# A vision-transformer block on one core: x loaded, reordered and transposed per token tile of eight images instead of per colour and half of the images

## The edit

A load of x now covers one tile: eight images x 3 colours x 4 patch rows on 96 partitions, in three descriptors (one for each colour, 32 partitions). Reordering works on 96 partitions, and a tile is transposed in two groups of four, 96 columns each, both through PSUM bank 0. ScalarE makes all copies of 384 columns. Two tiles are loaded ahead of the weights, tile 0 is transposed ahead of the loop, and iteration i transposes tile i + 1. In the weight means and the bias of the attention, bank 0 gives way to bank 1.

The diff, without renamed views and dropped names:

```diff
@@ -65,7 +65,8 @@
         cst = sb("cst", [P, 4])
 
 
-        x_in = sb("x_in", [P, HALVES, CH, PATCH * IMG])
+        XP = NI * CH * GRID
+        x_in = sb("x_in", [P, TILES, PATCH * IMG])
         tokw_a, tokw_b = sb("tokw_a", [P, PIX]), sb("tokw_b", [DR, PIX])
         tokwT = sb("tokwT", [P, KC, D])
         tokb_bc, tlnw_bc, tlnb_bc = sb("tokb_bc", [P, D]), sb("tlnw_bc", [P, D]), sb("tlnb_bc", [P, D])
@@ -92,7 +93,7 @@
         wsc = sb("wsc", [P, 8])
 
 
-        xT = sb("xT", [P, HALVES, KC, TPH * P])
+        xT = sb("xT", [P, TILES, 2, GRID * XP])
         x_re = sb("x_re", [P, 2, PATCH * IMG])
         y = sb("y", [P, TILES, D])
         h = sb("h", [P, TILES, D + 2])
@@ -167,22 +168,22 @@
 
         @block.sync
         def _(sp):
-            def load_x(g, ch):
-                src = x[g * IPH:(g + 1) * IPH, ch].rearrange("n (a b) w -> n a (b w)", a=GRID)
-                sp.dma_start(x_in[:, g, ch, :], src).then_inc(l_x[g][ch], 16)
-
-            load_x(0, 0)
+            def load_x(t):
+                for c_ in range(CH):
+                    src = x[t * NI:(t + 1) * NI, c_].rearrange("n (a b) w -> n a (b w)", a=GRID)
+                    sp.dma_start(x_in[c_ * NI * GRID:(c_ + 1) * NI * GRID, t, :], src).then_inc(l_x[t], 16)
+
+            load_x(0)
             sp.dma_start(tokw_a[:], tok_w[0:P, :]).then_inc(l_tokw[0], 16)
-            load_x(0, 1)
-            load_x(0, 2)
+            load_x(1)
             for dst, src in ((lnb_col[:, 0:1], ln_b[0:P]), (lnb_col[0:DR, 1:2], ln_b[P:D]),
                              (lnw_col[:, 0:1], ln_w[0:P]), (lnw_col[0:DR, 1:2], ln_w[P:D])):
                 sp.dma_start(dst, column(src)).then_inc(l_col, 16)
             sp.dma_start(bq_row[DR:DR + 1, :], bqkv.rearrange("(o d) -> o d", o=1)).then_inc(l_col, 16)
             sp.dma_start(wq_a[:], wqkv[0:P, :]).then_inc(l_wq, 16)
             sp.dma_start(wq_b[0:DR, :], wqkv[P:D, :]).then_inc(l_wq, 16)
-            for ch in range(CH):
-                load_x(1, ch)
+            for t in range(2, TILES):
+                load_x(t)
 
             for dst, src in ((mnw_col, mn_w), (mnb_col, mn_b)):
                 for r in range(P // DH):
@@ -326,19 +327,18 @@
             a.dma_start(tokw_b[:], tok_w[P:D, :]).then_inc(l_tokw[1], 16)
             a.dma_start(tokb_bc[:], tok_b.partition_broadcast(P)).then_inc(l_tokb, 16)
 
-            def x_evac(g, k):
-
-                act.wait_ge(s["xt"], g * KC + k + 1)
-                a.copy(xT[:, g, k, :].rearrange("p (n w) -> p w n", w=GRID),
-                       ps[:, k % 2, :].rearrange("p (w n) -> p w n", w=GRID)).then_inc(s["xt_act"], 1)
+            def x_evac(t, f):
+
+                act.wait_ge(s["xt"], 2 * t + f + 1)
+                a.copy(xT[:, t, f, :].rearrange("p (n w) -> p w n", w=GRID),
+                       ps[:, 0, 0:GRID * XP].rearrange("p (w n) -> p w n", w=GRID)).then_inc(s["xt_act"], 1)
 
             x_evac(0, 0)
+            x_evac(0, 1)
             act.wait_ge(s["wT"], 1)
             for i in range(3):
                 ins = a.copy(tokwT[:, 2 * i:2 * i + 2, :], ps[:, 5 + i, 0:2 * D].rearrange("p (a d) -> p a d", a=2))
             ins.then_inc(s["wT_evac"], 1)
-            for k in range(2, KC, 2):
-                x_evac(0, k)
 
             def h_evac(t):
                 act.wait_ge(s["hT_mm"], t + 1)
@@ -380,8 +380,9 @@
             for i in range(TILES + 2):
                 if 0 <= i - 2:
                     h_evac(i - 2)
-                for k in half_chunks(i):
-                    x_evac(1, k)
+                if i + 1 < TILES:
+                    x_evac(i + 1, 0)
+                    x_evac(i + 1, 1)
                 if i == TILES + 1:
                     weight_evac(0)
                 if 0 <= i - 2:
@@ -542,27 +543,17 @@
             v.memset(ones_mat[:], 1.0)
             v.memset(ps[:, 4, 0:2 * P], 0.0).then_inc(s["pre"], 1)
 
-            def x_evac(g, k):
-                dve.wait_ge(s["xt"], g * KC + k + 1)
-                v.tensor_copy(xT[:, g, k, :].rearrange("p (n w) -> p w n", w=GRID),
-                              ps[:, k % 2, :].rearrange("p (w n) -> p w n", w=GRID)).then_inc(s["xt_dve"], 1)
-
-            def x_order(g, ch):
-
-                dve.wait_ge(l_x[g][ch], 16)
-                n = g * CH + ch
-                if n >= 2:
-                    dve.wait_ge(s["xt"], 2 * (n - 1))
-                v.tensor_copy(x_re[:, n % 2, :].rearrange("p (w a b) -> p w a b", w=GRID, b=PATCH),
-                              x_in[:, g, ch, :].rearrange("p (a w b) -> p w a b", w=GRID,
-                                                          b=PATCH)).then_inc(s["x_re"], 1)
-
-            x_order(0, 0)
-            x_evac(0, 1)
-            x_order(0, 1)
-            x_order(0, 2)
-            x_evac(0, 3)
-            x_evac(0, 5)
+            def x_order(t):
+
+                dve.wait_ge(l_x[t], 16 * CH)
+                if t >= 2:
+                    dve.wait_ge(s["xt"], 2 * (t - 1))
+                v.tensor_copy(x_re[0:XP, t % 2, :].rearrange("p (w a b) -> p w a b", w=GRID, b=PATCH),
+                              x_in[0:XP, t, :].rearrange("p (a w b) -> p w a b", w=GRID,
+                                                         b=PATCH)).then_inc(s["x_re"], 1)
+
+            x_order(0)
+            x_order(1)
 
             W2 = 3 * D // 2
 
@@ -646,7 +637,7 @@
             def weight_mean(i, count):
                 dve.wait_ge(s["abs_mm"], i + 1)
                 o = 4 * i
-                link(v.tensor_scalar(wsc[:, o:o + 1], ps[:, i, 0:1], 1.0 / count, EPS_Q, ALU.mult, ALU.max))
+                link(v.tensor_scalar(wsc[:, o:o + 1], ps[:, 1, 0:1], 1.0 / count, EPS_Q, ALU.mult, ALU.max))
                 v.tensor_scalar(wsc[:, o + 2:o + 3], wsc[:, o:o + 1], 1.0 / 127.0, None, ALU.mult)
                 v.reciprocal(wsc[:, o + 1:o + 2], wsc[:, o:o + 1]).then_inc(s["wsc"], 1)
 
@@ -682,8 +673,8 @@
                 if i < TILES:
                     token_stats(i)
                     token_norm(i)
-                if i < CH:
-                    x_order(1, i)
+                if i + 2 < TILES:
+                    x_order(i + 2)
                 if i == 0:
                     centre_columns()
                 if i == 1:
@@ -693,7 +684,7 @@
                 if i == 6:
                     dve.wait_ge(s["mnb_mm"], 1)
                     dve.wait_ge(l_bproj, 16)
-                    v.tensor_tensor(attnb_bc[:], ps[:, 0, 0:D], bproj_bc[:], ALU.add).then_inc(s["attnb"], 1)
+                    v.tensor_tensor(attnb_bc[:], ps[:, 1, 0:D], bproj_bc[:], ALU.add).then_inc(s["attnb"], 1)
                 if 0 <= i - 2:
                     features(i - 2)
                 if i == 3:
@@ -963,22 +954,20 @@
             m = nc.tensor
             pe.wait_ge(s["const"], 1)
 
-            def x_turn(g, k):
-
-                n = g * KC + k
-                pe.wait_ge(s["x_re"], n // 2 + 1)
-                if g == 1 and k >= 2:
-                    pe.wait_ge(s["xt_act"], KC // 2 + k - 1)
-                elif n >= 2:
-                    pe.wait_ge((s["xt_act"], s["xt_dve"])[k % 2], (n - 2) // 2 + 1)
-                v = x_re[:, (n // 2) % 2, :]
+            def x_turn(t, f):
+
+                n = 2 * t + f
+                if f == 0:
+                    pe.wait_ge(s["x_re"], t + 1)
+                if n >= 1:
+                    pe.wait_ge(s["xt_act"], n)
+                v = x_re[0:XP, t % 2, :]
                 for wp in range(GRID):
-                    ins = m.transpose(ps[:, k % 2, wp * P:(wp + 1) * P],
-                                      v[:, (2 * wp + k % 2) * P:(2 * wp + k % 2 + 1) * P], ident[:])
+                    ins = m.transpose(ps[:, 0, wp * XP:(wp + 1) * XP],
+                                      v[:, (2 * wp + f) * P:(2 * wp + f + 1) * P], ident[0:XP, 0:XP])
                 ins.then_inc(s["xt"], 1)
 
             x_turn(0, 0)
-            x_turn(0, 1)
             for i in range(2):
                 pe.wait_ge(l_tokw[i], 16)
             for k in range(KC):
@@ -986,8 +975,7 @@
                 m.transpose(o[:, 0:P], tokw_a[:, k * P:(k + 1) * P], ident[:])
                 ins = m.transpose(o[:, P:D], tokw_b[:, k * P:(k + 1) * P], ident[0:DR, 0:DR])
             ins.then_inc(s["wT"], 1)
-            for k in range(2, KC):
-                x_turn(0, k)
+            x_turn(0, 1)
 
 
             W2 = 3 * D // 2
@@ -1009,15 +997,12 @@
                 ins.then_inc(s["colsum"], 1)
 
             def embed(t):
-                g, o = t // TPH, (t % TPH) * P
-                if t == TPH:
-                    pe.wait_ge(s["xt_act"], KC // 2 + KC)
+                pe.wait_ge(s["xt_act"], 2 * (t + 1))
                 if t >= 2:
                     pe.wait_ge(s["y_var"], t - 1)
                 for k in range(KC):
-                    if t == 0:
-                        pe.wait_ge((s["xt_act"], s["xt_dve"])[k % 2], k // 2 + 1)
```

(31 more changed lines are left out.)

## The computation

```python
def _patchify(x):
    N, C, H, W = x.shape
    x = x.reshape(N, C, H // P, P, W // P, P)
    x = x.transpose(0, 2, 4, 1, 3, 5)
    return x.reshape(N, H // P * (W // P), C * P * P)
...
patches = _patchify(x)
y = jnp.einsum('nsi,oi->nso', patches, W) + b
...
return (y - mu) / jnp.sqrt(var + EPS) * ln_w + ln_b
...
h = _L0_tok_ref(x, ...)
h = _layernorm(h + _L0_attn_ref(h, ...))
h = _layernorm(h + _L0_ffn_ref(h, ...))
```

## The kernel as it stood

| | before |
|---|---|
| time, median of 3 executions | 164.56 us |
| the three executions | 159.78, 164.76, 164.56 us |
| span of the profiled execution, first to last instruction | 162.1 us |
| mean granted TensorE clock, share of full | 0.935 |
| PE (TensorE) busy | 136.3 us (84%) |
| DVE (VectorE) busy | 120.4 us (74%) |
| ACT (ScalarE) busy | 85.3 us (53%) |
| POOL (GpSimd) busy | 83.0 us (51%) |

### Its profile

The page is one execution under the profiler, slowest core; times in us unless marked ns, Lnnn a source line. Parts: engine busy times, 40 slices in busy tenths (PEclk is TensorE's granted clock), DMA queues, the critical chain, the costliest instruction groups (busy, mean ns, idle before and its releaser), DMA issues.

```text
span 162.1 us, 2692 instructions
## 1 busy us (share of the span) xinstructions
PE 136.3 (84%) x777; PEld 86.2 (53%) x782; DVE 120.4 (74%) x392; ACT 85.3 (53%) x179; POOL 83.0 (51%) x116
## 2 busy tenths in 40 slices
PE   0498999799999978998997999999999778987460
PEld 0347358688888934665454655555545534433330
DVE  2144379877888779965865789988989895898953
ACT  3105201747224362396537746759586964679530
POOL 7300018767677637970014535547486693456621
PEclk9999999999999999999999999999999995569655
DMA  4999369400000000000000000000000000000021
GB/s 115 225 343 307 115 90 287 102 0 0 0 2 4 0 0 0 0 2 0 0 4 2 0 0 4 0 0 4 0 2 0 6 0 0 0 26 24 24 73 49
DMA packets 6111, 7.34 MB, mean 45 GB/s; under 512 B 1745, under 2 KB 4593, under 8 KB 6098
## 3 DMA queue, kind: packets, MB, share of 16 engines
q1 hardware_dynamic: 5778, 6.69, 14.2%
q0 software_dynamic: 96, 0.20, 0.8%
q10 hardware_dynamic: 224, 0.30, 0.8%
HBM read 6.39 MB, written 0.79 MB: 44 GB/s over the span
## 4 chain that ended last, share of the span: by engine, by line
PE 46%; DVE 26%; issue 9%; ACT 8%; DMA 4%; POOL 3%; SPq 0%; POOLq 0%; DVEq 0%; ACTq 0%
PE ps L1167 12%; DMA tokw_a<-in_L_tok_W_dram 4%; PE ps L1186 3%; PE ps L1220 3%; POOL st L241 2%; DVE qk L634 2%; ACT xT L414 2%; PE ps L1262 2%; PE ps L1272 2%; PE ps L1219 2%; PE ps L1241 2%; DVE wabs L643 2%; DVE e_qk L632 2%; PE ps L1199 2%; DVE st L612 2%
## 5 line engine op out<-in xcount | busy, mean ns | idle before, releaser
L265 POOL TENSOR_TENSOR RO<-VO,neg_half 128x12 f32<-128x12 f32 x8 | 18.4, 2298 | 24.9 <-DVE VO L807 24.9
L1167 PE MATMUL ps<-xT,x_in 128*128 128x512 f32 x48 | 25.0, 612 | 1.9 <-ACT xT L414 1.9
L332 ACT COPY xT<-ps 128x512 f32<-128x512 f32 x9 | 9.3, 1100 | 18.6 <-PE ps L976 18.6
L752 DVE TENSOR_TENSOR xT<-ps,mask 128x512 f32<-128x512 f32 x24 | 16.4, 685 | 3.5 <-PE ps L1167 3.1
L1020 PE MATMUL ps<-tokwT,xT 128*128 128x192 f32 x96 | 17.1, 328 | 0.0
L414 ACT COPY xT<-ps 32x384 f32<-32x384 f32 x32 | 15.0, 468 | 3.6 <-PE ps L1129 2.8
L1020 PEld LDWEIGHTS ps<-tokwT,xT 128*128 128x128 f32 x96 | 15.4, 190 | 0.9 <-issue 0.9
L278 POOL TENSOR_TENSOR x_in<-x_in,gout_bc 128x512 f32<-128x512 f32 x8 | 10.2, 1269 | 9.6 <-ACT x_in L468 7.6
L241 POOL TENSOR_TENSOR st<-st,neg_half 128x1 f32<-128x1 f32 x8 | 4.3, 542 | 20.3 <-DVE st L614 20.3
L976 PE MATMUL ps<-ident,x_re 128*128 128x128 f32 x48 | 9.0, 349 | 6.7 <-DVE x_re L556 6.2
L353 ACT ACTIVATE e_qk<-ps,cst,h 128x384 f32<-128x384 f32 x8 | 5.3, 668 | 15.3 <-PE ps L1045 15.3
(11 more groups left out here) (201 smaller groups left out, 354.2 us busy)
## 6 DMA issues: line engine op xcount, KB each, us to landing
x_in<-in_x_dram SPq DMA_DIRECT2D x6, 512.0 KB, 7.1
win_s<-in_L_ffn_w_in_dram SPq DMA_DIRECT2D x1, 768.0 KB, 8.1
out_dram<-y SPq DMA_DIRECT2D x8, 96.0 KB, 1.6
tokw_a<-in_L_tok_W_dram SPq DMA_DIRECT2D x1, 384.0 KB, 6.8
wq_a<-in_L_attn_Wqkv_dram SPq DMA_DIRECT2D x1, 288.0 KB, 3.8
wout_a<-in_L_ffn_w_out_dram SPq DMA_DIRECT2D x1, 256.0 KB, 6.4
gout_bc<-in_L_ffn_g_out_dram SPq DMA_DIRECT2D x1, 256.0 KB, 5.0
tokw_b<-in_L_tok_W_dram ACTq DMA_DIRECT2D x1, 192.0 KB, 3.5
```

Source lines behind the costliest of these rows:

```text
L265: g.tensor_tensor(RO[:, t % 2, :], VO[:, t % 2, :], neg_half[:], ALU.pow).then_inc(s["ro"], 1)
L332: a.copy(xT[:, g, k, :].rearrange("p (n w) -> p w n", w=GRID), ps[:, k % 2, :].rearrange("p (w n) -> p w n", w=GRID)).then_inc(s["xt_act"], 1)
L752: v.tensor_tensor(pT[:, t % 2, cc * 4 * P:(cc + 1) * 4 * P].rearrange("p (j n) -> p j n", j=4), ps[:, (0, 1, 0)[cc], :].rearrange("p (j n) ...
L1167: m.matmul(ps[:, bank, :], kT[:, t % 2, cc * P:(cc + 1) * P], qB[:, t % 2, cc * 4 * P:(cc + 1) * 4 * P], start=True, stop=True).then_inc(s ...
```

## Forecast, written ahead of the run

TensorE, waiting on one PSUM bank, was to set 6.1 us an iteration, bringing tile 7 to VectorE about 7.5 us later; 164.6 + 7.5 gave about 172. Predicted: 171.5 us, range 166.5 to 177.

## Measured

Slower: a run takes 10.3% more time than it did.

| | before | after |
|---|---|---|
| times of the comparison | 159.78 to 164.76 us, median 162.31 | 175.62 to 180.14 us, median 177.43 |
| ratio, 95% interval | | 1.103 [1.094, 1.113] |
| span of the profiled execution | 162.1 us | 173.5 us (its own time 175.62) |
| PE, DVE, ACT busy | 136.3, 120.4, 85.3 us | 135.9, 120.2, 89.4 us |
| VectorE starts on tile 0, 1, 3, 7 | 22.12, 27.12, 37.62, 58.37 us | 26.19, 34.94, 46.17, 72.37 us |

The change makes the kernel 10% slower. The ratio compares undisturbed executions alone, which for the kernel before are those near 160 us; in the execution behind the profile before, the granted clock fell at 134 us already, which is why the two spans differ by only 11.4 us.

A forecast was written before the change was run, and what follows sets the result against it.

The forecast's parts named there:

- The loop: First-stage iterations: both transpose groups share one PSUM bank, so TensorE alone needs 6.1 us each; VectorE stays below that.
- The start: Ahead of the loop: little gain, 0.5 us taken off; embedding of tile 1 starts near 27.0 us.
- The loads: At the start: x's descriptors were counted only as delaying wq's load, by three descriptors of 0.63 us each.
- wq's load: At the start: issued three descriptors later (0.63 us each), and the bias product needs it.
- Between tile 1 and tile 2: First iteration of the loop: embedding of tile 1 starts near 27.0 us, that of tile 2 near 32.
- A slip in the sum: End of the first stage: embedding of tile 7 near 64.5 us, VectorE has it at 66 instead of 58.37.
- The reference time: Whole kernel: 7.5 us later, added to 164.6, gives about 172 us.
- Carrying on: Stages behind the first: they depend on the last tile and move whole, by about 7.5 us.

## Looking back

### Why the prediction was wrong

The direction was right and the size was not: +7 us were forecast, the comparison says some 16.5.

- **The loop, seen rightly.** It was said that both transpose groups of a tile go through one PSUM bank, so that the in-order TensorE waits for the copy in between, and that this makes an iteration 6.1 us. Measured were 5.95 to 6.13 for a plain one, with 0.93 us of idle between the groups, and from the embedding of tile 2 to that of tile 7 32.3 us where 32.5 were forecast. It was also said that VectorE with its extra reorderings stays below TensorE. It does: with all reorderings left out, VectorE still needed 25.86 us from tile 3 to tile 7, against 26.20 in the changed kernel.
- **The start, mis-sized: this is the step that failed.** The prediction took 0.5 us off the head and put the embedding of tile 1 at 27.0 us. It came at 31.62, so 4.6 us were missing. The first transposes of tile 1, right ahead of it, started at 28.61 us, where the kernel before started this embedding at 24.87: 3.7 us later instead of 0.5 sooner. The other 0.4 us are in the two groups and two copies themselves, 3.0 us and not 2.6. Two things are behind the late start, and neither was priced:
  - *The loads.* Three narrow pieces were costed as a delay of wq's load (0.63 us each), not as a delay of tile 0 itself. The three pieces of tile 0 took 2.34 us to issue, against 0.65 for the first load before, and such pieces moved 208 GB/s at a DMA share of 0.51, where loads over 128 partitions moved 241 to 398 at 0.95 to 1.01. Reordering of tile 0 began at 9.34 us instead of 5.36. With one load of 96 partitions per tile it began at 4.50, and VectorE had tile 0 3.8 us sooner. How much of it is the issuing and how much the share of the engines, that run doesn't separate: its loads had a share of 1.01 and moved 247 GB/s.
  - *TensorE's rate.* TensorE was at the lower of its rates until about 26 us; before, it had left it at about 17.9. From the start of the four products with wq to VectorE's start on tile 0 it took 8.21 us instead of 5.22: 3.0 of the 4.07 us that VectorE was late at tile 0. The other 1.08 is the later start of the products (17.98 against 16.90). Why the lower rate lasted stays open. It isn't the late beginning or the 2.1 us of idle ahead of the products alone: with four tiles transposed ahead of the loop TensorE began at 6.18 us and had no pause over 0.3 us, and the embedding of tile 0 still took 4.21 us. With TensorE kept busy from 1.94 us on, the first product ran at the full rate (0.65 us) and the following ones, behind that idle time, did not.
- **Between tile 1 and tile 2, mis-sized too.** The gaps of the transpose-copy-transpose chain were counted as idle time alone, and tile 2 was put 5 us behind tile 1; it came 6.34 us behind. Behind the gaps the granted clock fell to 0.50 (33 to 36 us), and the embedding of tile 1 took 3.27 us, not 2.22. Such gaps are not always followed by a fall: with TensorE kept busy from the start, the same two gaps were followed by an embedding of 2.22 us.
- **A slip in the sum.** An embedding from 64.5 us that takes 2.12 gives VectorE tile 7 at 66.6 us, not at 66.
- **wq's load, beside the point.** It was expected three descriptors later, but it was issued at 8.61 us instead of 9.29; the products with it waited for ScalarE's copy of tokwT, which ended at 17.83. That copy had its input at about 15.0 us and began at 16.55, since ScalarE's program now copies the second group of tile 0 ahead of it.
- **The reference time.** The 7.5 us were added to 164.6, while the comparison goes by executions of the kernel before near 160. That made the miss in the ratio larger than the one in the absolute time: 171.5 was forecast and 177.4 measured.
- **Carrying on.** That the later stages move whole was right: VectorE was 14.0 us late at the last tile, and 14.0 us late at the first masked scores (89.14 against 75.11).

The main cause of the measured loss, as far as it is shown, is the serial handling of x, tile by tile, with nothing to overlap it: loads in three narrow pieces that delay the first tile, and in every iteration transpose, copy, transpose through one bank while TensorE waits. Repairing these two (one load per tile, two banks) brought the ratio to the kernel before from 1.103 [1.094, 1.113] down to 1.055 [1.039, 1.070], about half of the loss, in a form that has the last tile at 65.40 us. The loads alone brought it to 1.069 [1.056, 1.082]. The banks alone gave 1.089 and 1.095 in two forms, with intervals that overlap that of the changed kernel. Where VectorE takes up the last tile, each alone took back some 3 us of the 14.0 (69.45 us with the loads, 69.54 with the banks, 72.37 changed), and both together, with the small weight products set later, 8.3 (64.07). This second form took 172.5 us against 177.4; behind the loop it gave 3.4 us back, with the granted clock at 0.50 from 74 to 80 us.

The other half of the loss is not shown by any run. Of the 5.7 us that stay at the last tile with both repairs, 2.1 us lie between tile 0 and tile 1, where the embedding of tile 1 still waits for both copies, and 3.3 us from tile 3 on. There VectorE has three reorderings of 0.69 us that it didn't have before, which makes 2.1, and the displaced weight products add waits (2.09 us on TensorE in one place). That split of the 3.3 is argued from rows and wasn't tested. The lower rate at the start stayed in every one of the edited kernels (embedding of tile 0 in 3.35 to 4.21 us instead of 2.22): with both repairs the products with wq began at 13.99 us, 2.9 sooner than in the kernel before, and yet VectorE had tile 0 at 22.41 us, 0.3 later than there. Moving tiles 1 to 3 out of the loop again brought nothing in time (172.2 us): it cost 3.4 us ahead of the loop and gained 3.1 back up to tile 3, so it doesn't settle what the placement costs. Some 2.5 us of the difference in time have no row.

### What to carry to other kernels

Before you split a load into narrow pieces, price what it does to the first tile: the issue time of all its pieces (2.34 us instead of 0.38 with one load here) and the DMA share and rate of a stretch where only such loads run. A producer and a consumer that share one PSUM bank put their whole round trip into an in-order engine, and when you free the bank, the next engine in line may hold it just as long. Price an idle gap of TensorE with the instructions behind it: here gaps of 1 to 3 us were several times, though not always, followed by 2 to 4 us at half rate. And when you repair a kernel, follow the gain stage by stage: 8.3 us won at the last tile were 4.9 at the next mark, and the granted clock had fallen to 0.50 in between.

### What the runs showed of the hardware

- In edited kernels, waits of 1.34 us on TensorE were twice followed by an embedding of 3.7 us instead of 2.1, and one of 2.69 us by products of 1.33 and 1.49 us instead of 0.84 and 0.81. But the gaps of 0.93 us in the changed kernel from tile 2 on, five iterations in a row, were not, and neither was a gap of 1.35 us ahead of the embedding of tile 1 in the kernel with two banks (it took 2.22 us). The Trainium skill, page "TensorE: Matmul & The Clock Gate", section "HAM oscillation — how this bites in real kernels", tells of a kernel in which TensorE returns to the lower rate behind each of its waits for a DMA. The returns behind waits agree; that each wait has one does not hold for the gaps of 0.93 us here.
- At the start the granted clock reads 1.00 while the products take almost twice their time at full rate (18 to 26 us in the changed kernel; 1.12 against 0.65 us). With TensorE kept busy from 1.94 us on, the clock read 0.50 for the same 1.12 us (18 to 20 us). At the start of the changed kernel the durations are to be read, not the clock.
- In the changed kernel VectorE's minimum over 128x384 took 0.34 to 0.36 us four times and 0.70, 0.75 or 1.16 in others, and 2.50 at the time of a GpSimd memset of 2.66: it began inside the memset and ended 0.2 us after it (81.25 against 81.05). With both repairs it was 2.90, again ending 0.2 us behind the memset (73.96 against 73.75). In the kernel before, it began 0.48 us ahead of the memset and took 0.36, and the next one that uses SBUF alone, over 128x512, took 2.48 us (0.64 in the changed kernel, clear of the memset). The Trainium skill, page "GPSIMD Engine Reference", section "1. Specifications", lists SBUF interfaces that GpSimd shares with VectorE, with contention for some instructions; these times agree, though no run took the memset away. Whoever moves a VectorE instruction in time also moves what it collides with.
- The part behind the first masked scores, the same code in ten kernels, took 84.3 to 84.5 us or 87.0 to 87.8, with a granted clock of 0.92 to 0.93 or 0.84 to 0.88 in it. One profiled execution by itself can so be off by 3 us.
